# Order of the x loads, of VectorE's opening and of the third map's values in an attention kernel on eight cores

### What does this kernel compute?

```python
def _L0_gnn_ref(x, wq, wv, bv, wt, bt, gamma, beta, bn_mean, bn_var):
    x_q = jnp.einsum('dc,bcn->bnd', wq, x)
    x_k = jnp.einsum('dc,bcn->bdn', wq, x)
    energy = jnp.einsum('bnd,bdm->bnm', x_q, x_k)
    attn = jax.nn.softmax(energy, axis=-1)
    attn = attn / (EPS + attn.sum(axis=1, keepdims=True))
    x_v = jnp.einsum('dc,bcn->bdn', wv, x) + bv[None, :, None]
    x_r = jnp.einsum('bdn,bnm->bdm', x_v, attn)
    t = jnp.einsum('dc,bcn->bdn', wt, x - x_r) + bt[None, :, None]
    t = (t - bn_mean[None, :, None]) * jax.lax.rsqrt(bn_var + BN_EPS)[None, :, None]
    t = t * gamma[None, :, None] + beta[None, :, None]
    return x + jax.nn.relu(t)

# x: (128, 128, 1024) f32; wq: (32, 128); adj: (128, 128) serves as wv and as wt
x = _layernorm(x + _L0_gnn_ref(x, wq, adj, bv, adj, bt, gamma, beta, bn_mean, bn_var), axis=-1)
```

### What does the change do?

Four edits. SyncE issues the load of a later map ahead of the save of the squares, where before it stood behind it. In stage 1, slots 2 and 3, the value products of map 2 stand in the middle of the slot's attention products. On VectorE the two query splits of the first half of map 0 come before `bn_scale` and `adj_scaled`, and the last split comes after the first row maximum, with the waits of the first value products to suit. The zero products behind the first projection are 8 where they were 6, and 2 more follow the transpose of `adj_scaled`.

```diff
--- before.py
+++ after.py
@@ -228,7 +228,7 @@
 
         START_SLOTS = 2 * NB
 
-        WARM = (7, 6)
+        WARM = (7, 8, 2)
 
         block = ctx.enter_context(nc.Block())
 
@@ -295,10 +295,10 @@
             for b in range(1, XSLOTS):
                 sp.dma_start(x_sb[:, b, :], x[b]).then_inc(x_loaded[b], 16)
             for b in range(LAST):
+                if b >= 1 and b - 1 + XSLOTS < B:
+                    load_next(b - 1)
                 if b < SHUFFLED:
                     save_squares(b)
-                if b >= 1 and b - 1 + XSLOTS < B:
-                    load_next(b - 1)
                 if b >= 1 and b + 3 < B:
                     save_queries(b + 3)
                 if b == 0:
@@ -712,6 +712,8 @@
                               ALU.subtract).then_inc(bn_chain, 1)
             dve.wait_ge(made_const, 3)
             dve.tensor_scalar(bv_cols[:, :], zeros[:, :], vec[:, BV:BV + 1], None, ALU.add).then_inc(bn_chain, 1)
+            split_q(0, 0, 0)
+            split_q(0, 1, 0)
             dve.wait_ge(bn_chain, 4)
             dve.scalar_tensor_tensor(bn_scale[:, :], vec[:, GAMMA:GAMMA + 1], 0.5, bn_inv[:, :],
                                      ALU.mult, ALU.mult).then_inc(bn_chain, 1)
@@ -720,15 +722,13 @@
             dve.tensor_scalar(adj_scaled[:, :], adj_sb[:, :], bn_scale[:, 0:1], None, ALU.mult).then_inc(made_const, 1)
             dve.tensor_tensor(bn_part[:, :], bn_diff[:, :], bn_scale[:, :], ALU.mult).then_inc(bn_chain, 1)
 
-            split_q(0, 0, 0)
-            split_q(0, 1, 0)
             split_q(0, 1, 1)
             adj_parts()
-            split_q(0, 0, 1)
             for t in range(START_SLOTS):
                 row_max(t // NB, t % NB)
                 if t == 0:
                     product_low_part()
+                    split_q(0, 0, 1)
                 if t == 1:
                     first_recip(0)
                 if t == 2:
@@ -854,13 +854,16 @@
 
             def values_and_adj(b, half):
 
-                if half == 0 and b < 2:
+                if half == 0 and b == 0:
+                    pe.wait_ge(q_split, 3)
+                    pe.wait_ge(w_lo_done, 2)
+                elif half == 0 and b == 1:
                     pe.wait_ge(q_split, 4 * b + 4)
-                    if b == 0:
-                        pe.wait_ge(w_lo_done, 2)
                 else:
                     pe.wait_ge(vt_copied, copies_before(b) + half)
                 for i in range(4):
+                    if b == 0 and half == 0 and i == 2:
+                        pe.wait_ge(q_split, 4)
                     rows = slice((4 * half + i) * P, (4 * half + i + 1) * P)
                     o = turn_ps[:, i * 2 * C:(i + 1) * 2 * C]
                     pe.matmul(o, x_hi[:, b % 2, rows], w_hi[:, 0:2 * C], start=True, stop=False)
@@ -959,6 +962,7 @@
 
             pe.wait_ge(made_const, 4)
             pe.transpose(att_ps[:, 0, 0:C], adj_scaled[:, :], ident[:, :]).then_inc(const_mm, 1)
+            keep_warm(WARM[2])
             for t in range(START_SLOTS):
                 scores(t // NB, t % NB)
                 if t == 0:
@@ -1009,7 +1013,10 @@
                         attend(s, k, slice(NB // 2, NB))
                         continue
                     if s == 1 and k in (2, 3):
+                        attend(s, k, slice(0, NB // 2))
                         values_and_adj(2, k - 2)
+                        attend(s, k, slice(NB // 2, NB))
+                        continue
                     attend(s, k)
                     if s >= 2 and k == 0 and s + 2 < B:
                         values_adj_queries(s + 2, 3)
```

### What does the profiler show before the change?

The page is one execution under the profiler, slowest core; times in us unless marked ns, Lnnn a source line. Parts: engine busy times, 40 slices in busy tenths (PEclk is TensorE's granted clock), DMA queues, the critical chain, the costliest instruction groups (busy, mean ns, idle before and its releaser), DMA issues.

```text
span 371.6 us, 8369 instructions; the slowest of 8 cores (367.4 to 371.8 us)
## 1 busy us (share of the span) xinstructions
PE 355.5 (96%) x2753; PEld 338.5 (91%) x2753; DVE 284.0 (76%) x567; ACT 240.3 (65%) x378; POOL 158.3 (43%) x141
## 2 busy tenths in 40 slices
PE   7799999997999999999999999999999999999991
PEld 6689898997999999999999999999999999999991
DVE  3776874695788788788877878788878878898755
ACT  5597866754857666675858566685766667475511
POOL 1335514545533445555343455543334555331442
PEclk9899999999999999999999999999999999999997
DMA  6300016146182645538184443718354562713112
GB/s 173 122 4 0 2 59 145 26 144 141 71 240 90 193 109 180 143 123 218 59 228 113 162 125 135 205 59 244 96 186 117 170 155 113 171 75 97 59 57 114
DMA packets 28555, 45.75 MB, mean 123 GB/s; under 512 B 3424, under 2 KB 20704, under 8 KB 28512
## 3 DMA queue, kind: packets, MB, share of 16 engines
q1 hardware_dynamic: 28368, 44.96, 41.6%
q10 hardware_dynamic: 144, 0.26, 0.2%
HBM read 26.07 MB, written 19.14 MB: 122 GB/s over the span
## 4 chain that ended last, share of the span: by engine, by line
PE 86%; DVE 4%; issue 4%; DMA 2%; ACT 2%; POOL 0%; POOLq 0%; DVEq 0%; SPq 0%; ACTq 0%
PE att_ps L893 55%; PE score_ps L851 15%; PE turn_ps L882 4%; PE turn_ps L884 4%; PE turn_ps L883 4%; DMA x_sb<-x 2%; DVE neg_max L602 1%; PE score_ps L836 1%; ACT probs L476 1%; PE turn_ps L866 1%; PE turn_ps L867 1%; PE turn_ps L868 1%; DVE y_sb L687 0%; DVE last_stats L702 0%; DVE queries L581 0%
## 5 line engine op out<-in xcount | busy, mean ns | idle before, releaser
L893 PEld LDWEIGHTS att_ps<-values,probs 128*128 128x128 f32 x2048 | 247.9, 191 | 10.9 <-issue 0.6
L893 PE MATMUL att_ps<-values,probs 128*128 128x129 f32 x2048 | 249.7, 274 | 0.2 <-POOL values L358 0.2
L476 ACT ACTIVATE probs<-score_ps,neg_max 128x1024 f32<-128x1024 f32 x128 | 142.6, 1114 | 94.7 <-DVE neg_max L602 94.3
L602 DVE TENSOR_REDUCE neg_max<-score_ps 128x1 f32<-128x1024 f32 x128 | 155.8, 1217 | 30.1 <-PE score_ps L851 28.6
L851 PE MATMUL score_ps<-queries 96*128 96x512 f32 x256 | 86.5, 420 | 4.1 <-ACT probs L476 2.3
L365 POOL TENSOR_TENSOR y_sb<-y_sb,x_sb 128x1024 f32<-128x1024 f32 x15 | 35.4, 2363 | 80.5 <-ACT y_sb L486 79.6
L335 POOL TENSOR_TENSOR x_lo<-x_sb,x_hi 128x1024 fp32r<-128x1024 f32 x15 | 35.4, 2360 | 68.9 <-ACT x_hi L433 63.1
L342 POOL TENSOR_TENSOR vt<-vt,value_bias 128x512 f32<-128x512 f32 x32 | 40.9, 1278 | 21.4 <-ACT vt L445 21.4
L851 PEld LDWEIGHTS score_ps<-queries 96*128 96x128 f32 x256 | 40.0, 191 | 5.7 <-issue 5.3
L655 DVE SCALAR_TENSOR_TENSOR pre<-att_ps,col_inv,vt 128x128 f32<-128x128 f32 x128 | 37.7, 345 | 6.4 <-DVE col_inv L646 2.9
L358 POOL TENSOR_TENSOR values<-vt,values 128x256 f32<-128x256 f32 (+1 forms) x45 | 33.6, 760 | 8.6 <-DVE values L636 8.6
(11 more groups left out here) (82 smaller groups left out, 209.6 us busy)
## 6 DMA issues: line engine op xcount, KB each, us to landing
x_sb<-x SPq DMA_DIRECT2D x15, 512.0 KB, 5.3
out<-y_sb SPq DMA_DIRECT2D x15, 512.0 KB, 2.6
shuffle<-squares SPq DMA_DIRECT2D x14, 512.0 KB, 3.4
shuffled<-shuffle SPq DMA_DIRECT2D x56, 128.0 KB, 3.6
q_stage<-q_shuffle SPq DMA_DIRECT2D x39, 128.0 KB, 3.6
queries<-q_shuffle SPq DMA_DIRECT2D x39, 128.0 KB, 3.8
q_shuffle<-q_parts SPq DMA_DIRECT2D x13, 256.0 KB, 3.2
x_sb<-x SPq DMA_DIRECT2D x2, 256.0 KB, 2.9
```

Source lines behind the costliest of these rows:

```text
L476: act.activation(to, score, ACT.Exp, bias=neg_max[:, p, k:k + 1], accum_out=row_sum[:, p, k:k + 1]).then_inc(exp_done, 1)
L602: dve.tensor_reduce(neg_max[:, b % 2, k:k + 1], score_ps[:, k % 2, :], AX.X, ALU.max, negate=True).then_inc(max_done, 1)
L893: done = pe.matmul(att_ps[:, (b * NO + g) % 2, at:at + VW], probs[:, b % 2, i, j * P:(j + 1) * P], values[:, b % 2, i, :], start=(i == 0 a ...
```

### How long did it take before?

| what | value |
|---|---|
| time, median of 3 runs | 375.44 us (373.03 to 375.72) |
| the profiled execution's own time | 373.53 us |
| its span, slowest core (core 4) | 371.8 us |
| spans of the cores 0 to 7 | 369.8, 367.4, 367.5, 369.8, 371.8, 369.2, 371.6, 368.4 us |
| mean granted clock of the cores 0 to 7 | 0.997, 0.994, 0.993, 0.989, 0.988, 0.992, 0.990, 0.995 |
| busy, slowest core | TensorE 355.5 us (96%), VectorE 284.0 (76%), ScalarE 240.3 (65%), GpSimd 158.3 (43%) |
| chain of waits, slowest core | TensorE 86%, VectorE 4%, issue 4%, DMA 2%, ScalarE 2% |

### What happened to the run time?

The kernel now needs 1.2% less time.

The changed kernel took 370.76 us (median of 4 runs, 369.68 to 370.92) where the kernel before took 375.36 us (4 runs, 373.03 to 375.72). The ratio is 0.9884, with a 95% interval of 0.9851 to 0.9918: 4.4 us, or 1.2%, less (the two medians lie 4.6 us apart). I had forecast 373.2 us, 2.2 us less.

The account below looks back on a forecast made before the run. TensorE is busy nearly all the time from about 20 to 360 us, so only its waits can be won: 1.5 + 0.7 + 0.3 = 2.5 us on core 6, about 2 on the slowest core; 375.4 to 373.2 us, within 370.9 to 375.5.

Parts of the forecast that it names:

- a load of x that no longer stands behind the save of the squares: Core 6, SyncE's load of x: issued 1.5 us sooner and no longer behind 512 KB of squares, it wins 1.5 us.
- the third map's values: TensorE's 0.7 us wait for the copy that empties the second half's buffer goes, as half an attention slot comes between.
- the opening: Before and around the first scores: VectorE's new order and two more zero products, against later transpose and scores, net 0.3 us won.
- A gain of over 1%: Whole kernel faster by over 1%: chance 0.2, against 0.77 for within 1% and 0.03 for slower by over 1%.
- takes 1.5 of the 1.9 us: Core 6: the earlier load removes 1.5 us of the 1.9 us the scores waited for the exponent freeing their buffer.
- later loads cost TensorE nothing that the waits show: Loads of x after the first late one: no TensorE cost visible in the waits, so no gain was counted.
- 2.5 less 1: Core 6 wins 2.5 us; core 4, with a smaller late-load wait, about 1 us less; slowest core gains about 2 us.
- the first maximum, forecast to come sooner: Opening, VectorE: the new order gives the first row maximum sooner by one query split; part of the 0.3 us.
- The strongest way to the other side: Extra zero products at half clock hold back first scores, and squares behind the load delay the first relu: 376.0 us.

### Why was the prediction right in its way and too small in its size?

The forecast was 373.2 us, 2.2 us less, within 370.9 to 375.5 us, from three parts on one core: 1.5 us for a load of x that no longer stands behind the save of the squares, 0.7 us for a wait on the third map's values, 0.3 us for the opening. Measured were 4.4 us less (ratio 0.9884, interval 0.9851 to 0.9918), twice the forecast. The ratio puts the time at 371.1 us, just inside the range; the median itself, 370.76 us, lies 0.1 us below it. A gain of over 1%, which came, had been given a chance of only 0.2.

The load of x is the main cause. With nothing but the load put ahead of the squares the kernel took 0.9904 of the time before (0.9871 to 0.9937), 3.6 us less; with all of the change but this it took 0.9981 (0.9940 to 1.0021), not told from nothing. The forecast named the right mechanism on the right core, but the term was mis-sized: 1.5 us, where core 6 won 3.1 us between its first and its last residual addition (280.2 us before, 277.1 after), and core 4 won 2.1.

The size was off at one step: of the 1.9 us that TensorE had waited behind the late load on core 6, for the exponent that frees a score buffer, the forecast said that the change "takes 1.5 of the 1.9 us". It counted only the earlier issue, though the forecast had named the place in the queue too. The load also lands sooner after its issue, as 512 KB of squares no longer stand just before it. The first of these loads on core 6, before and after (KB, us from issue to landing):

```profile
x_sb<-x SPq DMA_DIRECT2D x1, 512.0 KB, 8.1
```

```profile
x_sb<-x SPq DMA_DIRECT2D x1, 512.0 KB, 4.7
```

Counted from the start of the residual addition, the load went out 1.4 us sooner and landed 3.4 us sooner behind that, so x came 4.8 us sooner, against a ScalarE that had waited 3.15 us. On all cores this first load landed 4.7 to 8.1 us after issue before and 3.5 to 4.7 us after. With the load put ahead of the squares but issued only 0.4 us sooner than before, instead of 1.4, it landed in 3.9 to 5.3 us on all cores and ScalarE did not wait for it on any, so the place in the queue does most of this. For the later loads on core 6 the landing hardly changed (4.8 to 5.7 us before, 4.3 to 5.5 after); they gain by the issue. The Trainium skill says in "DMA: Bandwidth & Descriptors", section "Queues, rings and completion order", that each DMA engine consumes the descriptors of one issuing engine in ring order. The landings of the first load, 8.1 us behind the squares and 4.7 us ahead of them, agree with that.

The step "later loads cost TensorE nothing that the waits show" missed too. TensorE's wait behind the first late load on core 6 was 1.9 us, but the stage that held it was 2.5 us longer than an undisturbed one (23.70 against 21.18 us: TensorE idle 2.2 us in it, and busy 21.5 us where 21.2 is usual), and later stages on this core lost 0.6 us more, mostly in pieces of 0.1 to 0.2. The view of the waits does not list all of a late start; the distance between the same instruction in two stages does. That a load was late was in the trace for every core: each waited for x three to seven times between 60 and 340 us, 1.1 to 5.8 us in all. After the change none does.

The step from one core to the metric was loose as well. By the forecast's own terms core 4, which ended last, would have won about 1.5 us (2.5 less 1), not the 2 that the sum was rounded to; it won 2.1 us in the stages alone. And the profile that was read was of an execution of 373.5 us, while the median was 375.4: stalls of this kind fall on other cores and stages in each execution, and the metric takes the worst. Over the runs, the mean span of all cores fell from 370.4 us before (26 runs) to 368.9 us with the load alone (10 runs), 1.5 us, but that of the slowest core of each run from 373.9 to 370.4 us, 3.5 us. The forecast's 1.5 us fits what a mean core wins by the load; that it does so is luck, as it was worked out for the most disturbed core.

The third map's values: the wait of 0.7 us is gone on every core, as forecast. In the metric it can't be seen by itself: with this edit alone the ratio was 0.9999 (0.9957 to 1.0040), as the slowest core of that run was one with late loads and a half clock. With the edit added to the load it was 0.9905 against 0.9904 for the load alone. What shows it is the mean span of all cores with even stages: 368.9 us with the load alone, 368.0 us with the two edits.

The opening: 0.3 us won was forecast. With the opening alone the ratio was 1.0001 (0.9963 to 1.0038), and the old opening with the other two edits gave 0.9905 (0.9870 to 0.9940) against 0.9884 for the whole change; the intervals overlap, and its worth in the metric stays open. The mean span of all cores was 368.0 us with either opening (4 runs each). The reasons I gave are at best half right. VectorE's order took away the waits it was meant for, but new ones came in their place. TensorE's waits on core 6 up to 25 us, before:

```profile
PE score_ps L851 <- DVE queries L581: 1.6, 1, 1.6
...
PE turn_ps L866 <- DVE w_lo L615: 1.3, 1, 1.3
PE score_ps L851 <- ACT probs L476: 0.4, 1, 0.4
```

and after:

```profile
PE score_ps L851 <- ACT probs L476: 1.1, 1, 1.1
PE att_ps L964 <- DVE adj_scaled L722: 0.8, 1, 0.8
PE turn_ps L869 <- DVE w_lo L615: 0.8, 1, 0.8
```

The query splits that come first hold back `adj_scaled` (0.8 us of wait), and the split moved behind the first row maximum holds back the second maximum and so its exponent (1.1 where 0.4 was). All of TensorE's listed waits up to 25 us on this core add up to 5.2 us before and 5.1 after. The first scores start at 10.90 us where they started at 10.45, the first row maximum at 11.71 where it was 11.70, and the second at 13.88 where it was 13.16: the first maximum, forecast to come sooner, does not, and the second comes later. The zero products did not keep the clock up either: with this opening alone four of eight cores still fell to half clock. In the profiled run of the whole change none did, in that of the kernel before four did; a part of the 3.7 us between these two spans is that draw, and not shown to be the change's doing. In the other three runs of the whole change three, one and four cores had a mean clock of 0.991 or less.

The strongest way to the other side, squares delayed behind the load and a late stage in their train, is real but did not come about here. It showed when the load went ahead of the squares but was held until they were ready: 0.9934 (0.9907 to 0.9961), with 1.45 us of wait on core 4 for the query parts that follow the squares. In the change SyncE issues the load about 1 us ahead of the squares, and behind 60 us ScalarE waits for no transfer on any core, neither for the relu nor for the query parts.

### What carries over to other kernels?

Where one engine issues all transfers, ask for each load how long its buffer has been free when it goes out, and what stands before it in the queue: moving a 512 KB load ahead of a 512 KB store whose reader had slack won both the issue time and the time in the queue. Look at all cores, and measure a stage by the distance between two occurrences of one instruction, not by the listed waits alone. Where the metric is the slowest of eight cores, a stall that strikes one core or another costs more in it than in the mean core: here 3.5 against 1.5 us. A wait taken away on every core may not show in the time of the slowest core while that core is held up by something else; take the largest and most variable cause first.

### What did the runs show of the hardware that was not expected?

Which cores fall to the half clock changes from run to run, and zero products can cost twice their time. TensorE's granted clock shows two levels, 1.00 and 0.50 of 2.4 GHz (values between are stretches that hold both). Core 4 before had idled 1.9 us ahead of the second projection and then ran at the lower level:

```profile
6.00:8.00 2.00, 0.15 (x1) 1.00 0.88 269
8.00:9.00 1.00, 0.94 (x3) 0.52 0.93 336
9.00:10.00 1.00, 1.00 (x5) 0.50 1.02 311
10.00:11.00 1.00, 1.00 (x7) 0.50 1.09 356
11.00:12.00 1.00, 1.00 (x7) 0.78 0.96 315
```

The Trainium skill ("TensorE: Matmul & The Clock Gate", section "Part 1: The HAM clock gate") puts it as "the default state is throttled, and activity releases the throttle", and the clock here did rise again while TensorE was busy. But which cores fall changes from run to run of nearly the same code: in the profiles, with the old opening four, one, two, two and three of eight, with the new one none, none and four. Over all runs, a mean clock of 0.991 or less (in the profiles a fallen core has 0.985 to 0.992, another 0.992 to 0.997) stood in 180 of 536 core records with the old opening and in 46 of 184 with the new one; whether the new opening makes it a little rarer is open. A core that falls reaches its attention products up to 3 us later (22.3 us on core 0 of the kernel with the load alone, 19.3 to 20.6 on the others). Added zero products are no sure guard, and they can be dear: with the new opening alone the eight behind the projection took 3.47 us on core 5, which fell to the half clock, and 1.95 us on core 6, which had not yet fallen:

```profile
8.54 3.47 PE L836 MATMUL score_ps<-zeros 128*128 128x128 f32 x16
```

```profile
7.43 1.95 PE L836 MATMUL score_ps<-zeros 128*128 128x128 f32 x16
```

The granted clock does not tell the whole of this. With all of the change but the load, core 4's record shows 1.00 in every stretch up to 72 us, and its eight zero products took longer still:

```profile
9.20 3.58 PE L836 MATMUL score_ps<-zeros 128*128 128x128 f32 x16
```

In the profiled run of the whole change the same eight took 1.95 us on six cores, 2.91 on core 0 and 2.69 on core 5, with 1.00 shown on all eight. So the counts of cores above are those that the record shows. In the first 13 us of a core the time of one repeated product should be read beside the granted clock; what slowed the products where 1.00 is shown stays open.
